# Chunk attention, window attention and feed-forward of a layer as one program

## The chip, the cores and the metric

The kernel runs on one core of one Trainium2 chip. The metric is the time of one execution on the device in microseconds (us). Engines by their short names: PE multiplies matrices (PEld is its load of weights), DVE does element work and sums along rows, ACT element-wise functions, POOL small element work, SP issues nearly all transfers (DMA). Each engine runs its own list of instructions strictly in order; one engine waits for another, or for a transfer, on a semaphore.

## The reference, cut to what matters

A network of two layers on 4096 tokens of width 256, all in float32. The first layer (long convolution and a mixture of experts) is not touched. The second has the two parts below; its feed-forward part is itself a small network of two layers, each a window attention and a gated feed-forward.

```
x = layernorm(x + chunk_attention(x))      # 16 heads, chunks of 64 tokens; a sigmoid gate on the mean of all chunks before
x = layernorm(x + inner(x))
inner: for l in (0, 1):
    h = shift_token(x)                     # half of the columns from the token before
    q, k, v = split(h @ wqkv[l])           # 8 heads of 64; q, k normalised, scaled and rotated
    x = x + softmax(q k in this and the previous window of 128 tokens) v @ wo[l]
    h = layernorm(shift_token(x)) * lg + lb
    a, g = split(h @ w1[l] + b1[l])
    x = x + (a * gelu(g)) @ w2[l] + b2[l]
```

## The kernel before

`network` calls one function for each stage. Five stages matter here, in this order: `chunk_attention`, `window_attention` of layer 0, `gated_ffn` of layer 0, `window_attention` of layer 1, `gated_ffn` of layer 1. Each opens a `Scope` with its own on-chip buffers, PSUM banks and semaphores, and a block with one program for each engine. At its end SP waits until the last result has been stored, the semaphores are cleared, and all engines meet at a barrier (`Scope.release`, L55). Only then does the next stage begin: SP issues its constants and first tiles, POOL its memsets.

`chunk_attention` and `window_attention` go over 32 tiles of 128 tokens, `gated_ffn` over 8 groups of 512. Tiles alternate between two buffers, `u` = 0 and 1. The first two and the last two tiles are written out, those between are a loop (`tile_pairs`, L72). The order within each engine is written by hand, and several tiles are in flight: in the chunk attention PE projects tile t+1 and transposes the input of tile t+2 (`turn_x`, L1345) while it works on the scores of tile t and the output of tile t-2.

SP's order in the chunk loop: load x of tile t+2, the two rows of gate values of tile t (`load_before`), the residual of tile t (`load_res`, which waits for the sum of tile t-2 on DVE), and the store of tile t-2 (which waits for ACT).

In the window attention the softmax denominators of a tile go through memory (`spread`, L219 and L223): SP stores 4 KB, waits for it, and reads it back, spread over all partitions, in two transfers of 128 KB together. DVE multiplies with them (`scale_o`, L436) in the middle of the next tile, ahead of that tile's third and fourth `mask_pair` (L418).

In `gated_ffn` the first work is `statistics` of group 0 on DVE, a power on POOL (L771), `normalise` on DVE (L853), eight transposes on PE (L921), a scaling on ACT (L805), and then the large matmuls (L940). The weights of the next stage are loaded ahead, through `prefetch`.

Of the kernel before, what the change touches and what calls it, by code (L numbers as in the profile page):

```python
# [1 line left out]

# [44 lines left out]
class Scope:  # L47


    def __init__(self, nc, stack, phase):  # L50
        self.nc, self.stack, self.phase, self.sems = nc, stack, phase, []
        stack.callback(self.release)
# [15 lines left out]
    def count(self, name, per_tile=1, by=1):  # L68
        return Count(self.sem(name), per_tile, by)

# [35 lines left out]
def window_attention(nc, layer, x_in, x_out, w_qkv, w_o, weights_in, qk_scale, rotary, ident_dram, mask_dram,  # L106
                     inv_rows, prefetch=None):
# [4 lines left out]


    with ExitStack() as stack:
        s = Scope(nc, stack, f"win{layer}")
        ident = s.sbuf("ident", [P, P])
        mask = s.sbuf("mask", [P, 3, 2, P])
        scales = s.sbuf("scales", [P, 4, HEAD_DIM])
        minus_half = s.sbuf("minus_half", [P, HEADS])
        floors = s.sbuf("floors", [P, 2, HEADS])  # L120
        x = [s.sbuf(f"x{u}", [P, DIM]) for u in (0, 1)]
        x_res = [s.sbuf(f"x_res{u}", [P, DIM]) for u in (0, 1)]
        x_shift = [s.sbuf(f"x_shift{u}", [P, P]) for u in (0, 1)]
        rot = [s.sbuf(f"rot{u}", [P, 4, HEAD_DIM]) for u in (0, 1)]
        rot_s = [s.sbuf(f"rot_s{u}", [P, 4, HEAD_DIM]) for u in (0, 1)]
        hT = [s.sbuf(f"hT{u}", [P, KT, P]) for u in (0, 1)]
        squares = s.sbuf("squares", [P, 2, INNER])
        norm2 = s.sbuf("norm2", [P, 2, HEADS])
        inv_norm = [s.sbuf(f"inv_norm{u}", [P, 2, HEADS]) for u in (0, 1)]
        by_cos = s.sbuf("by_cos", [P, 2, HEADS, HEAD_DIM])  # L130
        by_sin = s.sbuf("by_sin", [P, 2, HEADS, HEAD_DIM])
        turned = s.sbuf("turned", [P, 2, HEADS, HEAD_DIM])
        k_turned = s.sbuf("k_turned", [P, HEADS, HEAD_DIM])
        qT = s.sbuf("qT", [P, PAIRS, P])
        kT = s.sbuf("kT", [P, PAIRS, 2, P])
        v = s.sbuf("v", [P, 2, INNER])
        masked = s.sbuf("masked", [P, 2, 2, 2 * P])
        top = s.sbuf("top", [P, PAIRS, 2])
        bias = s.sbuf("bias", [P, PAIRS, 2])
        probs = s.sbuf("probs", [P, 2, 2, 2 * P])  # L140
        spare = s.sbuf("spare", [P, 2])
        total = [s.sbuf(f"total{u}", [P, HEADS]) for u in (0, 1)]
        inv_total = [s.sbuf(f"inv_total{u}", [P, HEADS]) for u in (0, 1)]
        inv_turned = [s.sbuf(f"inv_turned{u}", [HEADS, P]) for u in (0, 1)]
        inv_wide = [s.sbuf(f"inv_wide{u}", [P, PAIRS, P]) for u in (0, 1)]
        pT = s.sbuf("pT", [P, PAIRS, 4, P])
        oT = s.sbuf("oT", [P, PAIRS, P])
        y = [s.sbuf(f"y{u}", [P, DIM]) for u in (0, 1)]

        ps_qk = s.psum("ps_qk", [P, 2, INNER])  # L150
        ps_v = s.psum("ps_v", [P, INNER])
        ps_T = s.psum("ps_T", [P, 2, 4, P])
        ps_s = s.psum("ps_s", [P, 2, 2, 2 * P])
        ps_o = s.psum("ps_o", [P, PAIRS, P])
        ps_y = ps_o[:, 0:DIM // P, :].rearrange("p a b -> p (a b)")

        ident_in, const_in = s.sem("ident_in"), s.sem("const_in")
# [20 lines left out]
        with nc.Block() as block:  # L178

            @block.sync  # L180
            def _(sp):
                sp.dma_start(ident[:, :], ident_dram).then_inc(ident_in, DMA)

                def load(t, u):
                    sp.dma_start(x[u][:, :], x_in[bass.ds(t * P + 1, P), :]).then_inc(x_loaded[u], DMA)
                    sp.dma_start(x_shift[u][:, :], x_in[bass.ds(t * P, P), P:DIM]).then_inc(x_loaded[u], DMA)
                    sp.dma_start(rot[u][:, :, :], rotary[bass.ds(t * P, P), :, :]).then_inc(x_loaded[u], DMA)

                def load_res(t, u):
                    sp.dma_start(x_res[u][:, :], x_in[bass.ds(t * P + 1, P), :]).then_inc(res_loaded[u], DMA)  # L190

                def store(t, u):
                    wait(sp, y_done, t)
                    sp.dma_start(x_out[bass.ds(t * P + 1, P), :], y[u][:, :]).then_inc(y_stored[u], DMA)

                def reload(t, u):
                    wait(sp, hT_ps, t)
                    wait(sp, rot_ready, t)
                    load(t + 2, u)

                for u in (0, 1):
                    sp.sem_inc(y_stored[u], DMA)
                    load(u, u)
                    if u == 0:
# [4 lines left out]
                for u in (0, 1):  # L209
                    load_res(u, u)  # L210
                if prefetch:
                    prefetch(sp)
# [63 lines left out]
            def _(act):  # L276
# [49 lines left out]
                for a in (0, 1):  # L326
                    square(0, a)
# [2422 lines left out]
```

## Time and profile before

| | |
|---|---|
| median of 3 runs | 3081.97 us (3080.13 to 3083.39) |
| the profiled execution, its own time | 3082.12 us |
| its span, first to last instruction | 3080.3 us |
| PE busy, of the span | 2657.3 us (86%) |
| DVE busy | 1576.1 us (51%) |
| ACT busy | 1144.0 us (37%) |
| POOL busy | 577.2 us (19%) |
| mean granted PE clock, of full speed | 0.946 |
| chunk attention, first to last instruction | 1164.25 to 1456.6 us |
| window attention 0, first instruction | 1459.52 us |
| feed-forward 0, first instruction | 1997.88 us |
| window attention 1, first instruction | 2266.54 us |
| feed-forward 1, first instruction | 2804.94 us |

Busy shares are averages over the whole span, over stages with different limits. The times of the stages are those at which SP issued the first transfer of each. The 1.8 us between span and time lie outside what the trace shows.

### The profile page before, as it was taken

The page shows a single profiled execution, that of the slowest core. Times are in us where ns is not written, and L with a number is a line of the kernel's source. Part 1 is how long each engine was busy: PE and PEld are TensorE (multiplying, and loading weights), DVE is VectorE, ACT ScalarE, POOL GpSimd, SP SyncE. Part 2 cuts the span into 40 slices and gives each one's busy share as a digit, 9 for nine tenths or more (in the row PEclk, how much of TensorE's full clock was granted, in tenths as well). Part 3 has the DMA queues.
Part 4 walks back from the last instruction along what each step waited for, and adds up shares of the span by engine and source line. Part 5 has one row for each costly group of instructions (what it writes and reads, how often), then busy time and mean ns, then how long its engine had stood idle before and what let it go on. Part 6 is the DMA issues. An engine that isn't in the chain of part 4 may idle for free. (4 is left out here: it accounts for less than half of the span.)

```text
span 3080.3 us, 61053 instructions
## 1 busy us (share of the span) xinstructions
PE 2657.3 (86%) x20086; PEld 1924.0 (62%) x20087; DVE 1576.1 (51%) x4355; ACT 1144.0 (37%) x2676; POOL 577.2 (19%) x551
## 2 busy tenths in 40 slices
PE   3877785899999947997899999789979999996998
PEld 1446675899999935776555555555645555553655
DVE  4765563211111155997677777533337777773343
ACT  1660031122222224554555556411125665552111
POOL 0000030122222200111222222111112222221221
PEclk9998995799999978999999999989989999998999
DMA  2007725355555553221211111111121111111211
GB/s 59 28 24 239 225 86 168 118 185 182 177 185 178 181 172 104 63 63 60 81 52 56 56 53 51 52 56 52 34 73 56 49 53 53 56 51 51 65 55 38
DMA packets 237812, 280.25 MB, mean 91 GB/s; under 512 B 21931, under 2 KB 211716, under 8 KB 237575
## 3 DMA queue, kind: packets, MB, share of 16 engines
q1 hardware_dynamic: 213884, 241.00, 24.6%
q10 hardware_dynamic: 16906, 18.88, 2.0%
q0 software_dynamic: 6912, 18.88, 1.9%
q8 instruction: 72, 1.18, 0.1%
q14 instruction: 38, 0.30, 0.0%
HBM read 238.03 MB, written 40.67 MB: 90 GB/s over the span
## 5 line engine op out<-in xcount | busy, mean ns | idle before, releaser
L272 POOL TENSOR_TENSOR win_inv_norm<-win_norm,win_minus_half 128x8 f32<-128x8 f32 x128 | 236.0, 1863 | 728.0 <-DVE win_norm L395 728.0
L310 ACT ACTIVATE win_probs<-win_masked,win_bias,win_inv_norm 128x256 f32<-128x256 f32 x512 | 303.2, 596 | 90.6 <-DVE win_bias L424 90.6
L2435 PEld LDWEIGHTS expert_ps_h<-expert_xT,first_high 128*128 128x128 f32 x2304 | 270.5, 193 | 5.6 <-issue 2.0
L2435 PE MATMUL expert_ps_h<-expert_xT,first_high 128*128 128x128 f32 x2304 | 271.1, 276 | 1.4 <-DVE expert_xT L2399 0.8
L2454 PE MATMUL expert_ps_y<-first_low,expert_hT 128*128 x1152 | 260.4, 379 | 0.0
L418 DVE CUSTOM_DVE_ANT_0 win_masked<-win_ps_s,win_mask 128x256 f32<-128x256 f32 x512 | 196.4, 421 | 119.8 <-issue 97.0
L495 PE MATMUL win_ps_qk<-last_w_qkv,win_hT 128*128 128x512 f32 x512 | 254.6, 621 | 1.1 <-issue 1.1
L2454 PEld LDWEIGHTS expert_ps_y<-first_low,expert_hT 128*128 128x128 f32 x1152 | 213.3, 190 | 26.1
L2387 ACT ACTIVATE expert_hT<-expert_ps_h 128x512 f32<-128x512 f32 x144 | 86.1, 598 | 283.4 <-PE expert_ps_h L2435 283.4
L950 PE MATMUL ffn_ps_y<-last_w_down,ffn_hidden 128*128 128x256 f32 x768 | 174.4, 381 | 5.5 <-DVE ffn_hidden L885 5.5
L940 PE MATMUL ffn_ps_a<-ffn_hT,last_w_up 128*128 128x512 f32 (+1 forms) x384 | 178.2, 593 | 0.0
L950 PEld LDWEIGHTS ffn_ps_y<-last_w_down,ffn_hidden 128*128 128x128 f32 x768 | 143.7, 190 | 36.6 <-DVE ffn_hidden L885 11.1
L885 DVE SCALAR_TENSOR_TENSOR ffn_hidden<-ffn_ps_a,ffn_bias_up,ffn_act_g 128x512 f32<-128x512 f32 x96 | 71.8, 748 | 182.2 <-ACT ffn_act_g L820 182.2
L2399 DVE COPY expert_xT<-expert_ps_x 128x256 f32<-128x256 f32 x72 | 30.6, 425 | 255.2 <-PE expert_ps_x L2424 255.2
L820 ACT ACTIVATE ffn_act_g<-ffn_ps_g,ffn_bias_up 128x512 f32<-128x512 f32 x80 | 55.0, 687 | 285.3 <-PE ffn_ps_a L940 285.3
L550 PE MATMUL win_ps_T<-win_ident,win_probs 128*128 128x128 f32 x1024 | 159.9, 279 | 0.0
L535 PE MATMUL win_ps_s<-win_kT,win_qT 64*128 64x256 f32 x1024 | 148.1, 408 | 11.4 <-DVE win_top L418 10.6
L940 PE MATMUL ffn_ps_g<-ffn_hT,last_w_up 128*128 128x512 f32 x320 | 154.1, 605 | 3.6 <-ACT ffn_hT L805 3.6
L317 ACT COPY win_pT<-win_ps_T 128x512 f32<-128x512 f32 x256 | 148.4, 580 | 21.7 <-PE win_ps_T L550 21.6
L550 PEld LDWEIGHTS win_ps_T<-win_ident,win_probs 128*128 128x128 f32 x1024 | 116.4, 141 | 59.3 <-issue 49.0
L495 PEld LDWEIGHTS win_ps_qk<-last_w_qkv,win_hT 128*128 128x128 f32 x512 | 89.9, 195 | 89.3 <-issue 89.3
L2410 DVE COPY expert_y<-expert_ps_y 128x256 f32<-128x256 f32 x72 | 30.6, 425 | 217.8 <-PE expert_ps_y L2454 217.8
(266 smaller groups left out, 4841.3 us busy)
## 6 DMA issues: line engine op xcount, KB each, us to landing
first_high<-expert_up SPq DMA_DIRECT2D x72, 1024.0 KB, 5.1
first_low<-taps_by_start SPq DMA_DIRECT2D x32, 576.0 KB, 5.4
first_low<-taps_by_start ACTq DMA_DIRECT2D x32, 576.0 KB, 4.9
win_inv_wide<-inv_rows SPq DMA_DIRECT2D x128, 128.0 KB, 2.9
first_low<-expert_down SPq DMA_DIRECT2D x8, 1024.0 KB
first_low<-out_rows SPq DMA_DIRECT2D x16, 512.0 KB, 8.8
win_rot<-rotary SPq DMA_DIRECT2D x64, 128.0 KB, 2.1
inner<-win_y SPq DMA_DIRECT2D x64, 128.0 KB, 1.7
```

Source lines behind the costliest of these rows:

```text
L272: pool.tensor_tensor(inv_norm[u][:, a, :], norm2[:, a, :], minus_half[:, :], ALU.pow)\
L310: act.activation(probs[:, p % 2, j, :], masked[:, p % 2, j, :], ACT.Exp, bias=bias[:, p, j:j + 1], scale=inv_norm[u][:, 0, h:h + 1], accum ...
L317: act.copy(pT[:, p, :, :], ps_T[:, p % 2, :, :]).then_inc(pT_sb.sem, 1)
L418: dve.tensor_tensor_reduce(out=masked[:, p % 2, j, :], in0=ps_s[:, j, p % 2, :], in1=mask[:, which, :, :].rearrange("p a k -> p (a k)"), s ...
L495: mm = pe.matmul(ps_qk[:, a, :], hT[u][:, k, :], w_qkv[:, k, a * INNER:(a + 1) * INNER], start=(k == 0), stop=(k == KT - 1))
L535: mm = pe.matmul(ps_s[:, j, p % 2, :], qT[half, p, :], kT[half, p, :, :].rearrange("d a k -> d (a k)"), start=True, stop=True)
L550: mm = pe.transpose(ps_T[:, p % 2, n, :], probs[:, p % 2, n // 2, (n % 2) * P:(n % 2 + 1) * P], ident[:, :])
L940: mm = pe.matmul(bank[0:m, f % 2, :], w_up[:, k, cols:cols + m], hT[:, k, :], start=(k == 0), stop=(k == KT - 1))
L950: mm = pe.matmul(ps_y[:, b, (n % 2) * DIM:(n % 2 + 1) * DIM], hidden[:, f, n * P:(n + 1) * P], w_down[:, f, :], start=(f == 0), stop=(f == ...
L2387: act.activation(hT[u][:, 4 * n:4 * n + 4, :], ps_h[:, u, n, :].rearrange("p (f t) -> p f t", f=4), ACT.Gelu)\
L2435: mm = pe.matmul(ps_h[:, u, n, f * P:(f + 1) * P], w_up[u][:, k, cols], xT[u][:, k, :], start=(k == 0), stop=(k == KT - 1))
L2454: mm = pe.matmul(ps_y[:, u, 0:DIM], hT[u][:, f, :], w_down[:, bass.ds((expert * FT + f) * DIM, DIM)], start=(f == 0), stop=(f == FT - 1))
```

## The change

The stages become generators (`Stage`): each engine's program is cut at three `yield`s into its first pieces, the loop, and a last piece. `in_turn` strings them together for every engine: the first piece of stage n+1 is placed ahead of the last piece of stage n, and the next pieces behind it. `run` makes one block of several stages: chunk attention, window attention 0 and feed-forward 0 are one program, window attention 1 and feed-forward 1 another. Between these two, and at the end, semaphores are still cleared and all engines meet.

In place of the barrier stand two kinds of waits. `before.stored` lets SP load the first tiles of a stage when the tiles that they need have been stored (long before the end). `before.read(engine, bank)` lets PE write to a PSUM bank when the last reader of the stage before is through; five PSUM tensors (`banks`, eight banks in all) are now shared by all stages. The buffers of all stages lie on the chip side by side. Constants that layers share (identity, mask, the constants -0.5) are loaded or set once.

Two things change within the chunk attention. The transposes of x and of the output get a bank of their own (`ps_x`), where they shared one with the second half of the probabilities; four waits of PE go. And SP loads x of tile t+3 between the residual of tile t and the store of tile t-2, where it did so behind this store, at the head of its tile t+1.

The second half of a tile in the chunk loop on SP (the rows are: line, then destination and source; ISA and REGISTER_ALU rows are waits and addresses). Before:

```order
L1080 DMA chunk_before_v<-cum_v 64x256
L1080 ISA
L1080 DMA chunk_before_v<-cum_v 64x256
L1057 ISA
L1057 DMA chunk_x_res<-stage 128x256
L1075 ISA
L1075 DMA stage<-chunk_y 128x256
L44 REGISTER_ALU
L1053 ISA
L1053 DMA chunk_x<-stage 128x256
```

After:

```order
L1209 DMA chunk_before_v<-cum_v 64x256
L1209 ISA
L1209 DMA chunk_before_v<-cum_v 64x256
L1186 ISA
L1186 DMA chunk_x_res<-stage 128x256
L45 REGISTER_ALU
L1182 ISA
L1182 DMA chunk_x<-stage 128x256
L1204 ISA
L1204 DMA stage<-chunk_y 128x256
```

The next load of x, behind the store and its wait (L1075) before, now stands ahead of it (L1204), behind the residual.

The end of window attention 0 and the start of feed-forward 0 on SP; `inv_rows` and `win_inv_wide` are the trip of the denominators through memory, first for tile 30, then for tile 31. Before:

```order
L194 DMA inner<-win_y 128x256
L190 DMA win_x_res<-stage 128x256
L219 DMA inv_rows<-win_inv_turned 8x128
L223 DMA win_inv_wide<-inv_rows 64x4x128 x2
L194 DMA inner<-win_y 128x256
L219 DMA inv_rows<-win_inv_turned 8x128
L223 DMA win_inv_wide<-inv_rows 64x4x128 x2
L194 DMA inner<-win_y 128x256
L178 UNCONDITIONAL_BRANCH
L706 UNCONDITIONAL_BRANCH
L709 DMA ffn_x<-inner 128x4x256
```

After:

```order
L256 DMA inner<-win_y 128x256
L252 DMA win_x_res<-stage 128x256
L803 DMA ffn_x<-inner 128x4x256
L805 DMA ffn_x_shift<-inner 128x4x128
L803 DMA ffn_x<-inner 128x4x256
L805 DMA ffn_x_shift<-inner 128x4x128
L816 DMA ffn_gain<-ln_g 128x2
L817 DMA ffn_offset<-ln_b 128x2
L818 DMA ffn_bias_up<-b 128x12
L819 DMA ffn_bias_tail<-b 42x12
L820 DMA ffn_bias_down<-b 128x256
L286 DMA inv_rows<-win_inv_turned 8x128
```

Nine transfers of the feed-forward (its first two groups and five constants) now stand ahead of the trip for tile 30.

PE at the same place; `win_pT,win_v` are the values of tile 31, `win_oT` its output projection. Before:

```order
L550 MATMUL win_ps_T<-win_ident,win_probs 128x128 x4
L572 MATMUL win_ps_qk<-win_ident,win_inv_total 8x128
L550 MATMUL win_ps_T<-win_ident,win_probs 128x128 x4
L563 MATMUL win_ps_o<-win_pT,win_v 64x128 x16
L577 MATMUL win_ps_o<-last_w_o,win_oT 128x256 x4
L178 UNCONDITIONAL_BRANCH
L910 UNCONDITIONAL_BRANCH
L921 MATMUL ffn_ps_T<-ffn_ident,ffn_normed 128x128 x8
L940 MATMUL ffn_ps_g<-ffn_hT,last_w_up 128x512 x2
```

After (all PSUM tensors are now called `last_ps`):

```order
L627 MATMUL last_ps<-last_ident,win_probs 128x128 x4
L649 MATMUL last_ps<-last_ident,win_inv_total 8x128
L627 MATMUL last_ps<-last_ident,win_probs 128x128 x4
L640 MATMUL last_ps<-win_pT,win_v 64x128 x16
L1027 MATMUL last_ps<-last_ident,ffn_normed 128x128 x8
L654 MATMUL last_ps<-last_w_o,win_oT 128x256 x4
L1061 MATMUL last_ps<-ffn_hT,last_w_up 128x512 x20
L1061 MATMUL last_ps<-ffn_hT,last_w_up 106x512 x2
```

The feed-forward's first eight transposes have moved ahead of the last output projection, and the branches of the two blocks are gone.

The diff, cut to its core (lines that only move to another indentation are left out; the programs of the other engines and of `gated_ffn` get their `yield`s and `before.read`s in the same way; `before.stored` asks here for the first four chunk tiles, or the first eight window tiles):

```diff
+def in_turn(programs):
+    for n, program in enumerate(programs):
+        next(program)
+        if n:
+            finish(programs[n - 1])
+        next(program)
+        next(program)
+    finish(programs[-1])
...
 # window_attention, SP
+            if before:
+                before.stored(sp)
             for u in (0, 1):
                 sp.sem_inc(y_stored[u], DMA)
                 load(u, u)
...
+            yield
             if prefetch:
                 prefetch(sp)
             reload(0, 0)
+            yield
...
             load_res(TILES - 1, 1)
+            yield
             spread(TILES - 2, 0, TILES // 2 - 1)
...
 # window_attention, PE
+            if before:
+                before.read(pe, 1)
             turn_x(0, 0, 0)
             pe.wait_ge(weights_in, 2 * (layer + 1) * DMA)
+            if before:
+                before.read(pe, 0)
             for a in (0, 1):
                 project(0, 0, a)
+            if before:
+                before.read(pe, 3)
             project_v(0, 0)
+            yield
             turn_q(0)
...
 # chunk_attention, SP
-                def tile(t, u, i, more):
-                    if not beyond(t + 2):
-                        wait(sp, xT_ps, t)
-                        load(t + 2, u)
+        def tile(t, u):
             load_before(t, u)
             load_res(t, u)
+            if not beyond(t + 3):
+                wait(sp, xT_ps, t + 1)
+                load(t + 3, 1 - u)
             if not before(t, 2):
                 store(t - 2, u)
...
 # chunk_attention, PE: turn_x, turn_o, turn_probs
-                        wait(pe, pT_sb, t - 3)
...
-                    wait(pe, pT_sb, t + 1 if not beyond(t + 1) else t)
...
-                    if b == 1:
-                        if not before(t, 2):
-                            wait(pe, oT_sb, t - 2)
-                        wait(pe, xT_sb, t + 2 if not beyond(t + 2) else TILES - 1)
...
 # network
+            run(nc, (chunks, win, ffn(0, Scope(nc, part, "ffn0", p), win, inner[0], inner[1], a["b1"][0], a["b2"][0], a["ln_g"][0], a["ln_b"][0],
+                                      None, load_window(1))))
...
+            run(nc, (win, ffn(1, Scope(nc, part, "ffn1", p), win, inner[2], out, a["b1"][1], a["b2"][1], a["ln_g"][1], a["ln_b"][1], stage[1])))
```

## Rows read from the trace of the kernel before

**Rows 1.** Waits in the chunk loop, 1215 to 1430 us: total, times, longest.

```profile
PE chunk_ps_T L1345 <- DMA chunk_x<-stage: 17.9, 26, 1.0
```

**Rows 2.** Timeline, DVE: first instruction of chunk tiles 2, 30 and 31 (start, duration).

```profile
1200.68 1.22 DVE L1271 TENSOR_TENSOR chunk_scores<-chunk_ps_s,chunk_causal 128x1024 f32<-128x1024 f32 x1 [0.62 <-PE chunk_ps_s L1393]
...
1432.66 1.23 DVE L1271 TENSOR_TENSOR chunk_scores<-chunk_ps_s,chunk_causal 128x1024 f32<-128x1024 f32 x1 [0.20 <-PE chunk_ps_s L1393]
...
1440.34 1.22 DVE L1271 TENSOR_TENSOR chunk_scores<-chunk_ps_s,chunk_causal 128x1024 f32<-128x1024 f32 x1
```

**Rows 3.** Timeline, chunk to window 0: POOL, ACT and PE; in brackets idle time and releaser.

```profile
1453.16 0.19 POOL L1130 TENSOR_TENSOR chunk_shift<-chunk_mean_rstd,chunk_minus_one 128x1 f32<-128x1 f32 x1
...
1455.98 0.60 ACT L1199 ACTIVATE chunk_y<-chunk_res,chunk_shift,chunk_rstd 128x256 f32<-128x256 f32 x1 [1.99 <-POOL chunk_shift L1130]
...
1460.67 0.95 POOL L256 MEMSET win_v<- 128x1024 f32 x1
...
1463.92 0.45 PE L485 MATMUL win_ps_T<-win_ident,win_x 128*128 128x128 f32 x1 [11.18 <-DMA win_rot<-rotary]
...
1469.78 0.73 POOL L265 TENSOR_TENSOR win_rot_s<-win_rot,win_scales 128x256 f32<-128x256 f32 x1 [8.15 <-DMA win_mask<-window_mask]
...
1474.40 3.26 POOL L272 TENSOR_TENSOR win_inv_norm<-win_norm,win_minus_half 128x8 f32<-128x8 f32 x2 [3.89 <-DVE win_norm L395]
```

**Rows 4.** Timeline, window 0 to feed-forward 0: SP, DVE, POOL and PE.

```profile
1970.53 0.30 SPq L219 DMA_DIRECT2D inv_rows<-win_inv_turned  x1
...
1980.04 0.42 DVE L418 CUSTOM_DVE_ANT_0 win_masked<-win_ps_s,win_mask 128x256 f32<-128x256 f32 x1 [1.35 <-ACT win_probs L310]
...
1984.51 0.20 DVE L430 RECIPROCAL win_inv_total<-win_total 128x8 f32<-128x8 f32 x1 [0.66 <-ACT win_probs L310]
...
1985.36 0.29 SPq L219 DMA_DIRECT2D inv_rows<-win_inv_turned  x1
...
1990.32 0.69 DVE L436 TENSOR_TENSOR win_oT<-win_ps_o,win_inv_wide 128x512 f32<-128x512 f32 x1 [5.61 <-DMA win_inv_wide<-inv_rows]
...
1991.07 3.37 PE L577 MATMUL win_ps_o<-last_w_o,win_oT 128*128 128x256 f32 x8 [3.67 <-DVE win_oT L436]
...
2002.66 0.36 SPq L726 DMA_DIRECT2D ffn_bias_down<-b  x1
...
2002.74 0.29 DVE L836 BATCH_NORM_STATS2 ffn_stats<-ffn_x 128x6 f32<-128x128 f32 x1 [7.84 <-DMA ffn_x_shift<-inner]
...
2004.89 0.17 DVE L846 TENSOR_SCALAR ffn_var_eps<-ffn_mean_var 128x4 f32<-128x4 f32 x1
...
2007.99 1.01 POOL L771 TENSOR_TENSOR ffn_rstd<-ffn_var_eps,ffn_minus_half 128x4 f32<-128x4 f32 x1 [9.47 <-DMA ffn_bias_down<-b]
...
2015.01 3.75 PE L940 MATMUL ffn_ps_g<-ffn_hT,last_w_up 128*128 128x512 f32 x4 [1.79 <-ACT ffn_hT L805]
```

**Rows 5.** Timeline, window 1 to feed-forward 1: SP, DVE and PE.

```profile
2779.93 0.30 SPq L219 DMA_DIRECT2D inv_rows<-win_inv_turned  x1
...
2788.52 0.42 DVE L418 CUSTOM_DVE_ANT_0 win_masked<-win_ps_s,win_mask 128x256 f32<-128x256 f32 x1 [0.41 <-ACT win_probs L310]
...
2792.53 0.20 DVE L430 RECIPROCAL win_inv_total<-win_total 128x8 f32<-128x8 f32 x1 [0.64 <-ACT win_probs L310]
...
2807.76 1.20 SPq L715 DMA_DIRECT2D ffn_x_outer<-stage  x1
...
2812.44 0.36 SPq L726 DMA_DIRECT2D ffn_bias_down<-b  x1
...
2823.82 3.75 PE L940 MATMUL ffn_ps_g<-ffn_hT,last_w_up 128*128 128x512 f32 x4 [1.79 <-ACT ffn_hT L805]
```

**Rows 6.** Transfers behind feed-forwards 0 and 1: size, median us to landing.

```profile
ffn_x_shift<-inner SPq DMA_DIRECT2D x2, 256.0 KB, 5.2
...
ffn_x_outer<-stage SPq DMA_DIRECT2D x2, 512.0 KB, 6.7
```

**Rows 7.** Timeline, start of window 1: POOL's first product.

```profile
2277.34 0.72 POOL L265 TENSOR_TENSOR win_rot_s<-win_rot,win_scales 128x256 f32<-128x256 f32 x1 [8.69 <-DMA win_mask<-window_mask]
```

More of the change, by code:

```diff
@@ L1 @@
 from contextlib import ExitStack
+from dataclasses import dataclass
 import numpy as np
@@ L252, in _, with gpsimd @@
+        def gpsimd(pool):
+            for q in (rot_ready, norm_inv):
+                q.prime(pool)
+            if layer == 0:
                 pool.memset(minus_half[:, :], -0.5).then_inc(consts_set, 1)
@@ L618 @@
+        return Stage(sync, gpsimd, scalar, vector, tensor, stored, read)
+    return at_layer
 HIDDEN = DIM * 4 * 2 // 3
@@ L757, in _, with gpsimd @@
+        def gpsimd(pool):
+            for q in (rstd_done, x_biased) + ((y_rstd_done,) if final else ()):
+                q.prime(pool)
+            if layer == 0:
                 pool.memset(minus_half[:, :], -0.5).then_inc(consts_set, 1)
@@ new lines, in gpsimd, with scalar, norm_affine, group @@
+            tile_pairs(pool, GROUPS // 2, group)
+            yield
+            if final:
+                whole_block_rstd(GROUPS - 1)
+        def scalar(act):
+            for q in (hT_sb, gelu_done):
+                q.prime(act)
+            act.wait_ge(const_in, 5 * DMA)
+            def norm_affine(g):
+                wait(act, hT_ps, g)
+                wait(act, up_ps, g - 1)
+                for k in range(KT):
+                    act.activation(hT[:, k, :], ps_T[:, k, :], ACT.Identity,
+                                   bias=offset[:, k:k + 1], scale=gain[:, k:k + 1]).then_inc(hT_sb.sem, 1)
+            norm_affine(0)
+            yield
+            yield
+            def group(g, u, i, more):
+                for f in range(HT):
+                    n = rows(f)
+                    wait(act, up_ps, g, f + 1)
+                    if f < 2:
+                        wait(act, hidden_done, g - 1, f + HT - 1)
+                    else:
+                        wait(act, hidden_done, g, f - 1)
+                    g_in, g_out = g_rows(f)
+                    bias = bias_up[:, 1, f:f + 1] if f < HT - 1 else bias_tail[G_AT:G_AT + TAIL, 1, f:f + 1]
+                    act.activation(g_out, g_in, ACT.Gelu, bias=bias).then_inc(gelu_done.sem, 1)
+                if more:
+                    norm_affine(g + 1)
+            tile_pairs(act, GROUPS // 2, group)
+            yield
@@ L956 @@
+        return Stage(sync, gpsimd, scalar, vector, tensor, stored, read)
+    return at_layer
 C_HEADS = 16
```

2307 lines of the change are left out of this document (1181 added, 1126 removed).

## The prediction

> **What bounds the kernel now.** I read the shares by engine first: PE is busy for 86% of the span, so a gain must come from stretches in which PE stands still. Then the timeline around each boundary, the waits inside the chunk loop, and SP's own rows.
>
> At the boundaries the reader is to see one pattern. PE ends its last matmul, a result is stored, all engines meet, and only then do loads, sums and powers of the next stage begin. PE stood still for 11.18 us ahead of window 0 [rows 3]. Between the last denominators of window 0 (DVE, 1984.51) and the first large matmul of feed-forward 0 (PE, 2015.01) lie 30.5 us in which PE does little [rows 4]; at feed-forward 1 it is 31.3 us (2792.53 to 2823.82) [rows 5]. In this time SP waits for a store, then for 512 KB loads; DVE waits for these; POOL waits for a bias that was loaded last, although its variance had been ready since 2005.06 [rows 4].
>
> In the chunk loop PE waits for x in every tile: 17.9 us in 26 tiles, 0.69 each [rows 1]. The load of x is issued behind a store that waits for ACT.
>
> The first layer, which is over at 1164 us, is not touched. Window and feed-forward loops keep their waits; I count nothing there.
>
> **The chunk loop.** Tile 2 begins on DVE at 1200.68 and tile 30 at 1432.66: 28 tiles of 8.29 us. Tile 30 is the first for which SP has no x left to load; it takes 7.68 us (to 1440.34), and the row that ends it shows no idle time of DVE [rows 2]. That is what DVE needs with everything else in place. PE without its wait needs 8.29 - 0.69 = 7.60. In the new order x follows the residual, which comes before the end of the tile, and no longer the store, which follows ACT in the next tile; so x is there when PE asks. The removed waits for a shared bank do not appear among the waits of the loop and bring nothing by themselves. The floor is 7.68, which would give 28 x 0.61 = 17 us. At the other end part of PE's wait comes back elsewhere and 0.4 a tile remains, 11 us. With DVE and PE so close together I take 7.75: **15 us**.
>
> **Chunk to window 0.** POOL is through with tile 30 at 1453.35. Its memsets for the window now come right there: two of 0.95 and three short ones, 2.0 together by the spacing of these rows (estimate). PE transposes the first x at 1455.4 instead of 1463.92 [rows 3]: 8.5 earlier, its loads having been issued two tiles ahead. DVE's first product waited for POOL's, and this for the mask (1469.78), which is now there as well: one more us, so POOL's powers move from 1474.40 to about 1465. Then the last piece of the chunk attention is in the way. DVE sums tile 31 only behind the key product that needs these powers (3.26 us for two); POOL's three factors, ACT's normalisation, and behind it on ACT the copy of q follow. About 2.5 of the 3.2 us which that tail takes now (POOL's 1453.35 to the end of ACT's last row, 1456.58) are on the path to the scores of tile 0. 9.5 - 2.5 = **7 us**, between 4 (all of it, and a late gate row for chunk tile 30, as 13 transfers of the window stand ahead of it on SP) and 10 (none).
>
> **Window 0 to feed-forward 0.** The reciprocal of tile 31's totals ends at 1984.71. Behind it on DVE come no longer the trip through memory but the statistics, 2.4 (2002.74 to 2005.06 now). From POOL's power to the first large matmul it is 7.0 (2007.99 to 2015.01). Ahead of this matmul the output projection of tile 31 now also stands; 3.37 in its row, while PE waits 1.79 for ACT there anyway: 1.6 more. Together 11.0, the matmul at 1995.7 [rows 4]. The projection's own denominators are there in time: their trip takes 1985.36 to 1990.32, 5.0, and ends while DVE still normalises.
>
> The price: SP issues nine feed-forward transfers ahead of the trip of tile 30. They took 5.1 us, from 1997.88 (in the table above) to 2003.02, less 0.8 for the identity that is not loaded again: the trip begins at 1974.8 (1970.53 + 4.3), not at 1970.53. Alone it would end at 1979.8. But 1.5 MB stand in front of its 4 KB: the last of these loads the fourth, is issued 1.5 us after the first (three steps of the 5.1 us for ten) and takes 5.2 [rows 6], so they are in at 1977.2, about one us after the 4 KB would be alone. The product with the denominators (0.69) then ends at about 1982.3, and DVE's third mask pair, at 1980.04 before, begins **2.3 us late**; on DVE everything of tile 31 queues behind, on ACT its exponentials, on PE the transposes of probabilities. Bounds: 0.5 (no queueing) and 4.5 (both legs loaded). Matmul at 1998.0 instead of 2015.01: **17 us**, between 14 and 20.
>
> The Trainium skill ("DMA: Bandwidth & Descriptors", "Queues, rings and completion order") states that a transfer's semaphore is raised only after every earlier write of the same DMA engine has landed. It speaks against this order on SP: by it the 4 KB wait for all of the feed-forward's loads, without it the two boundaries would bring about 3 us more, 58 in all. No row here shows a small store behind large loads.
>
> **Window 1 to feed-forward 1.** The same with the outer residual, 512 KB more for each group. The transfers were issued over 7.9 us (2804.94, in the table, to 2812.80), less 1.2 for the identity: the trip of tile 30 begins at 2786.6 instead of 2779.93 [rows 5]. The last large load is issued at 2807.76, 2.8 after the first, and takes 6.7 [rows 6]: in at 2789.4, again about one us after the 4 KB alone; 1.5 us with what stands behind it. Trip over at 2793.1, product at 2793.8, third mask pair 5.3 us late (2788.52 before). Totals at 2792.73 + 5.3, plus the same 11.0: 2809.0 instead of 2823.82. **15 us**, between 11 (9 us late) and 18.
>
> **Feed-forward 0 to window 1.** The barrier stays. The identity is not issued (0.5), and POOL's product no longer waits for the mask (2277.34) [rows 7], after which the second half of the chain, from ACT's squares, decides: **1 us**, between 0.5 and 1.5.
>
> **Sum.** 15 + 7 + 17 + 1 + 15 = 55. The profiled execution took 3082.1 (span 3080.3 and 1.8 around it), the median is 3082.0: **3027 us**. All bounds at their ends give 3015 and 3042.
>
> **Rivals.**
> - *The chunk loop finds another wait.* PE's output projection shares a bank with v and waits for ACT's copies; were this next in line, the 15 us are gone: 3042. Against it: tile 30 had these waits and took 7.68 [rows 2].
> - *The trips crawl.* If both legs of the trip take the landing times of the large loads [rows 6], tile 31 is about 6 and 12 us late instead of 2.3 and 5.3: 3037. For it: the read of 128 KB could meet the same queue; against: by then the loads are in.
> - *The clock holds.* The first four large matmuls took 3.75 [rows 4, 5] after 12 to 18 us of nearly no work; taken as the lower of the clock's levels (1.2 GHz), they would take 1.9 at 2.4 GHz. With 3 to 5 us of idle time, PE may stay at 2.4 GHz and save some 3 us at each of two boundaries: 3021. Against: the projection took 3.37 after an idle 3.67 [rows 4].
> - *The loops get dearer* (the slower side). All buffers lie elsewhere and PSUM banks are shared; if conflicts cost each of the 64 window tiles 0.86 us, the 55 us are eaten, and at 1 us the time is 3091. Nothing in the rows speaks for it: every engine has the same work and waits there.
> - *Nothing moves*, were PE at work throughout; its idle 11.18 us [rows 3] excludes that nearly.
>
> **How the numbers follow.** Forecast 0.67, the other wait 0.12, the trips 0.08, the clock 0.08, dearer loops 0.03, nothing 0.02. Leaving out the last two, 3012 to 3043 takes in the first four and the bounds. About 0.2% (6 us) is what a measurement of this kernel can tell from no change; all of the first four are faster by more: faster 0.95, same 0.02, slower 0.03.
>
> **What would show it.** Right: chunk tiles of 7.7 to 7.8 us with no wait of PE for x; PE's first window transposes 2 us after POOL's factors of tile 30; DVE waiting for the denominators of tile 30 in the last tile of each window stage, 2 us and 5 us; first large matmul about 13 us after the last totals. Wrong: a new releaser in the chunk loop, the trip's wait near 10 us, or window tiles longer than before.

## The result, and the profile after

The changed kernel takes 3026.9 us (median of 4 runs, 3023.6 to 3028.8) against 3082.7 us of the kernel before beside it (3080.1 to 3088.6): a ratio of 0.9818, 95% interval 0.9803 to 0.9833. The forecast was 3027, the range 3012 to 3043. The profiled execution has a span of 3026.7 us, 53.6 less than before.

That the median agrees with the forecast to 0.1 us is luck: several terms of the sum were off, and their errors nearly cancel. The table goes through the program by the same landmarks in both traces (starts of rows; a mask pair is one of DVE's rows that write `win_masked`).

| stretch | before | after | difference | predicted |
|---|---|---|---|---|
| first layer, to the first load of chunk x | 1164.8 | 1168.9 | +4.2 | 0 |
| chunk: first load to tile 2 | 35.9 | 36.2 | +0.3 | 0 |
| chunk tiles 2 to 29 | 232.0 | 213.3 | -18.6 | -15 |
| chunk tile 30 to the first mask pair of window 0 | 48.4 | 42.2 | -6.2 | -7 |
| window 0, tile 0 to tile 29 | 464.0 | 466.4 | +2.3 | 0 |
| tile 29 to the third pair of masks of tile 31 | 35.0 | 38.5 | +3.5 | +2.3 |
| to the last reciprocal | 4.5 | 4.1 | -0.4 | 0 |
| to the first large matmul of feed-forward 0 | 30.5 | 10.6 | -20.0 | -19.3 |
| to POOL's power for group 1 | 16.3 | 14.3 | -2.0 | 0 |
| to the power for group 7 | 184.7 | 184.7 | 0.0 | 0 |
| to the first mask pair of window 1 | 72.3 | 70.6 | -1.7 | -1 |
| window 1, tile 0 to tile 29 | 466.3 | 466.7 | +0.3 | 0 |
| tile 29 to the third pair of masks of tile 31 | 34.0 | 41.6 | +7.6 | +5.3 |
| to the last reciprocal | 4.0 | 4.3 | +0.3 | 0 |
| to the first large matmul of feed-forward 1 | 31.3 | 9.3 | -22.0 | -20.3 |
| to the power for group 1 | 16.3 | 14.4 | -2.0 | 0 |
| to DVE's last row | 234.5 | 234.5 | 0.0 | 0 |

The first row is not the change's: over all profiles of this study the first load of chunk x was issued between 1162.1 and 1170.1 us, in code that none of the kernels changes. Without it the change gave 58.4 us up to DVE's last row. The other rows compare one profile with one: stretches at the stage boundaries differ by up to 2.6 us between kernels of this study that have the same order of instructions there, so only what is clearly larger is the change's for certain.

The busy time of each engine in four stretches of the changed kernel: the chunk loop, the 15 us ahead of feed-forward 0's first large matmul, and the first group of each feed-forward. Columns: from and to, length, then busy time and number of instructions of each engine, granted PE clock, busy share of the DMA engines, GB/s.

```profile
core 0: us, PE busy (x) PEld busy (x) DVE busy (x) ACT busy (x) POOL busy (x), PEclk, DMA share, GB/s
1205.09:1418.43 213.34, 211.75 (x2590) 176.52 (x2588) 206.35 (x448) 131.49 (x335) 34.93 (x109) 1.00 0.22 67
1965.00:1980.00 15.00, 10.73 (x65) 9.03 (x66) 7.83 (x38) 6.25 (x15) 3.36 (x2) 0.77 0.09 28
1980.12:1994.39 14.27, 14.27 (x35) 6.37 (x34) 4.82 (x18) 3.00 (x5) 0.00 (x0) 1.00 0.46 156
2771.57:2785.92 14.35, 14.35 (x34) 6.46 (x35) 4.79 (x18) 3.44 (x5) 1.89 (x2) 1.00 0.03 10
```

The same of the kernel before (chunk loop, the 14 us ahead of the first large matmul, first group):

```profile
1200.68:1432.66 231.98, 213.41 (x2581) 175.18 (x2578) 210.65 (x448) 133.03 (x335) 35.16 (x109) 1.00 0.20 62
2001.00:2015.00 14.00, 1.94 (x8) 1.59 (x9) 4.38 (x22) 1.67 (x3) 3.36 (x2) 0.50 0.78 243
2015.01:2031.26 16.25, 16.25 (x34) 7.25 (x35) 4.40 (x17) 3.45 (x5) 0.01 (x1) 0.88 0.00 0
```

In the chunk loop PE was at work for 92% (213.41 of 231.98) and is now for 99%; among its waits there, x no longer appears. Ahead of the large matmuls PE had 1.94 us of work in 14 and the clock stood at its lower level (0.50, 1.2 GHz); now it has 10.73 in 15, the clock is up before the large matmuls begin (1.00, 2.4 GHz), and the first group is 2.0 us shorter.

Chunk attention to window 0 in the changed kernel, which answers to [rows 3]: DVE's product with the gate values of chunk tile 30, POOL's last factor for this tile, its last memset, PE's first transposes, the first powers, and the last row of the chunk attention.

```profile
1431.85 0.43 DVE L1445 TENSOR_TENSOR chunk_o_cross<-chunk_before_v,chunk_cross 128x256 f32<-128x256 f32 x1 [1.41 <-DMA chunk_before_v<-cum_v]
...
1440.11 0.19 POOL L1272 TENSOR_TENSOR chunk_shift<-chunk_mean_rstd,chunk_minus_one 128x1 f32<-128x1 f32 x1
...
1441.28 0.95 POOL L324 MEMSET win_kT<- 128x1024 f32 x1
...
1442.28 0.48 PE L562 MATMUL last_ps<-last_ident,win_x 128*128 128x128 f32 x1 [4.46 <-POOL win_kT L324]
...
1451.46 3.43 POOL L338 TENSOR_TENSOR win_inv_norm<-win_norm,win_minus_half 128x8 f32<-128x8 f32 x2 [8.43 <-DVE win_norm L471]
...
1456.57 0.60 ACT L1343 ACTIVATE chunk_y<-chunk_res,chunk_shift,chunk_rstd 128x256 f32<-128x256 f32 x1 [5.43 <-POOL chunk_shift L1272]
```

The transposes begin 2.0 us after POOL's factors, behind its memsets, as forecast. POOL's last factor itself comes later than before: 21.7 us after the start of tile 30, where it was 20.5. The difference lies in PE's transposes of this tile's output, its projection and the copy between them, which take 3.27 us at a granted clock of 0.50 (first line, changed kernel) and took 2.07 at 1.00 (second line, before; columns as above):

```profile
1434.58:1437.85 3.27, 2.76 (x8) 1.46 (x6) 1.57 (x6) 0.86 (x2) 0.19 (x1) 0.50 0.14 45
1448.83:1450.90 2.07, 1.61 (x10) 1.08 (x8) 1.57 (x6) 0.37 (x1) 0.00 (x0) 1.00 0.18 63
```

Window 0 to feed-forward 0, which answers to [rows 4]: SP's first feed-forward load and the trip of tile 30's denominators, DVE's product with them, the third mask pair, the last reciprocal, POOL's power, PE's output projection and first large matmuls.

```profile
1952.47 0.39 SPq L803 DMA_DIRECT2D ffn_x<-inner  x1
...
1957.89 0.29 SPq L286 DMA_DIRECT2D inv_rows<-win_inv_turned  x1
...
1961.33 1.25 SPq L290 DMA_DIRECT2D win_inv_wide<-inv_rows  x2
...
1964.84 0.69 DVE L512 TENSOR_TENSOR win_oT<-last_ps,win_inv_wide 128x512 f32<-128x512 f32 x1 [4.89 <-DMA win_inv_wide<-inv_rows]
...
1965.46 0.42 DVE L494 CUSTOM_DVE_ANT_0 win_masked<-last_ps,win_mask 128x256 f32<-128x256 f32 x1
...
1969.57 0.19 DVE L506 RECIPROCAL win_inv_total<-win_total 128x8 f32<-128x8 f32 x1
...
1972.66 1.01 POOL L868 TENSOR_TENSOR ffn_rstd<-ffn_var_eps,ffn_minus_half 128x4 f32<-128x4 f32 x1 [17.15 <-DVE ffn_var_eps L947]
...
1977.67 2.61 PE L654 MATMUL last_ps<-last_w_o,win_oT 128*128 128x256 f32 x8
...
1980.12 10.46 PE L1061 MATMUL last_ps<-ffn_hT,last_w_up 128*128 128x512 f32 x24
```

Window 1 to feed-forward 1, which answers to [rows 5], the same rows:

```profile
2741.81 0.38 SPq L803 DMA_DIRECT2D ffn_x<-inner  x1
...
2750.60 0.29 SPq L286 DMA_DIRECT2D inv_rows<-win_inv_turned  x1
...
2753.84 1.24 SPq L290 DMA_DIRECT2D win_inv_wide<-inv_rows  x2
...
2757.35 0.69 DVE L512 TENSOR_TENSOR win_oT<-last_ps,win_inv_wide 128x512 f32<-128x512 f32 x1 [8.05 <-DMA win_inv_wide<-inv_rows]
...
2762.26 0.19 DVE L506 RECIPROCAL win_inv_total<-win_total 128x8 f32<-128x8 f32 x1
...
2771.57 6.68 PE L1061 MATMUL last_ps<-ffn_hT,last_w_up 128*128 128x512 f32 x15
```

The new wait of DVE for the denominators of tile 30 is in both: 4.89 and 8.05 us, where 2 and 5 were forecast. The second part of the trip (read issued to DVE's product) takes 3.51 and 3.51. The first part, from the issue of the 4 KB store to the issue of the read, takes 3.44 and 3.24.

### The profile page after: what moved, and what is told of

It is laid out like the page before. It is cut to its first block and busy times, and to the rows that moved or that the text cites. A ratio compares the mean times of both kernels' runs of the same rounds, so it can differ in the third digit from the quotient of the medians.

```text
span 3026.7 us, 60870 instructions
## 1 busy us (share of the span) xinstructions
PE 2655.9 (88%) x20086; PEld 1929.4 (64%) x20087; DVE 1570.7 (52%) x4355; ACT 1142.5 (38%) x2676; POOL 568.3 (19%) x545
## 5 line engine op out<-in xcount | busy, mean ns | idle before, releaser
L1061 PE MATMUL last_ps<-ffn_hT,last_w_up 128*128 128x512 f32 (+1 forms) x704 | 304.8, 592 | 0.1
L494 DVE CUSTOM_DVE_ANT_0 win_masked<-last_ps,win_mask 128x256 f32<-128x256 f32 x512 | 196.2, 420 | 120.5 <-issue 99.1
L572 PE MATMUL last_ps<-last_w_qkv,win_hT 128*128 128x512 f32 x512 | 253.3, 619 | 1.2 <-issue 0.7
L1061 PEld LDWEIGHTS last_ps<-ffn_hT,last_w_up 128*128 128x128 f32 (+1 forms) x704 | 132.5, 188 | 162.8 <-issue 162.0
L2603 PEld LDWEIGHTS expert_ps_y<-first_low,expert_hT 128*128 128x128 f32 x1152 | 213.3, 190 | 26.1
L1045 PE MATMUL last_ps<-last_w_down,ffn_hidden 128*128 128x256 f32 x768 | 174.4, 381 | 5.5 <-DVE ffn_hidden L993 5.5
L1045 PEld LDWEIGHTS last_ps<-last_w_down,ffn_hidden 128*128 128x128 f32 x768 | 143.7, 190 | 36.6 <-DVE ffn_hidden L993 11.1
L627 PE MATMUL last_ps<-last_ident,win_probs 128*128 128x128 f32 x1024 | 160.4, 280 | 0.0
L612 PE MATMUL last_ps<-win_kT,win_qT 64*128 64x256 f32 x1024 | 147.1, 406 | 10.9 <-DVE win_top L494 10.5
L391 ACT COPY win_pT<-last_ps 128x512 f32<-128x512 f32 x256 | 148.3, 579 | 21.6 <-PE last_ps L627 21.5
L627 PEld LDWEIGHTS last_ps<-last_ident,win_probs 128*128 128x128 f32 x1024 | 116.6, 142 | 59.4 <-issue 48.8
```

Source lines behind the costliest of these rows:

```text
L391: act.copy(pT[:, p, :, :], ps_T[:, p % 2, :, :]).then_inc(pT_sb.sem, 1)
L494: dve.tensor_tensor_reduce(out=masked[:, p % 2, j, :], in0=ps_s[:, j, p % 2, :], in1=mask[:, which, :, :].rearrange("p a k -> p (a k)"), s ...
L572: mm = pe.matmul(ps_qk[:, a, :], hT[u][:, k, :], w_qkv[:, k, a * INNER:(a + 1) * INNER], start=(k == 0), stop=(k == KT - 1))
L612: mm = pe.matmul(ps_s[:, j, p % 2, :], qT[half, p, :], kT[half, p, :, :].rearrange("d a k -> d (a k)"), start=True, stop=True)
L627: mm = pe.transpose(ps_T[:, p % 2, n, :], probs[:, p % 2, n // 2, (n % 2) * P:(n % 2 + 1) * P], ident[:, :])
L1045: mm = pe.matmul(ps_y[b][:, (n % 2) * DIM:(n % 2 + 1) * DIM], hidden[:, f, n * P:(n + 1) * P], w_down[:, f, :], start=(f == 0), stop=(f == ...
```

## Experiments

Each is compared with the kernel before on the same chip; stretches are those of the table.

**The order on SP alone.** The kernel before with the new place of chunk x, and nothing else (the core of it; for this the first two and the last four tiles are written out around the loop):

```diff
-                def tile(t, u, i, more):
-                    if not beyond(t + 2):
-                        wait(sp, xT_ps, t)
-                        load(t + 2, u)
+                wait(sp, xT_ps, 0)
+                load(2, 0)
+                def tile(t, u):
                     load_before(t, u)
                     load_res(t, u)
+                    if not beyond(t + 3):
+                        wait(sp, xT_ps, t + 1)
+                        load(t + 3, 1 - u)
                     if not before(t, 2):
                         store(t - 2, u)
...
```

> The kernel before, with SP's new order in the chunk loop alone: x of tile t+3 is loaded behind the residual and ahead of the store; the shared PSUM bank, its four waits and all barriers stay. If the load order is what the chunk loop gained from: tiles 2 to 29 take 213 to 215 us in place of 232.0 (7.6 to 7.7 each), PE's wait for x is gone, the whole is about 18 us faster, 3064. If the bank of its own carries part of it (the second half of the probabilities waits in this kernel for ACT's copy of x, and the transposes of x for the copies of the probabilities): tiles stay above 7.9 us, the gain is 5 to 11 us, 3072 to 3078.

Measured: 3063.5 us, ratio 0.994 (0.992 to 0.9961). Tiles 2 to 29 take 213.4 us. Busy times in that stretch:

```profile
1200.44:1413.87 213.43, 211.78 (x2590) 176.55 (x2588) 206.45 (x448) 131.56 (x335) 35.00 (x109) 1.00 0.22 67
```

They are those of the changed kernel. The place of one load brings the whole gain of the chunk loop.

**The bank alone.** The changed kernel with x loaded behind the store again (the edit above backwards).

> The changed kernel with the old order of SP in the chunk loop: x of tile t+2 is loaded behind the store of tile t-3, at the head of tile t; the bank of its own stays. If the load order is all: tiles return to 8.2 to 8.3 us with PE waiting for x in each, tiles 2 to 29 take 230 to 232 us, the whole is 18 us slower than the changed kernel, 3045. If the bank carries part: tiles of 7.8 to 8.1, 3032 to 3040.

Measured: 3045.7 us in one run; tiles 2 to 29 take 230.6 us. PE's wait for x in 25 tiles (total, times, longest) and the busy times:

```profile
PE last_ps L1490 <- DMA chunk_x<-stage: 16.3, 25, 0.9
```

```profile
1204.90:1435.49 230.59, 213.38 (x2580) 175.12 (x2578) 210.39 (x448) 133.00 (x335) 35.20 (x109) 1.00 0.20 62
```

The bank of its own with its four waits less is worth at most 1.4 us (232.0 to 230.6), and nothing once x is early (213.4 with the shared bank, 213.3 without it).

**The trip first.** In the changed kernel SP issues the trip of tile 30 before it turns to the feed-forward:

```diff
             load_res(TILES - 1, 1)
-            yield
             spread(TILES - 2, 0, TILES // 2 - 1)
+            yield
             store(TILES - 2, 0)
```

> The changed kernel, with the trip of tile 30's denominators through memory ahead of the feed-forward's first loads on SP, at both window stages. If the trip was late because it stood behind these loads: from the first mask pair of tile 29 to the third of tile 31 it takes 35 and 34 us again, in place of 38.5 and 41.6; no wait of DVE for the denominators of tile 30 over 1 us; the loads, issued 3 to 4 us later, are still there before the statistics; 3.5 + 7.6 = 11 us faster than the changed kernel, 3016. If the loads then meet the reads of the trip or come too late for the statistics: half of that, 3021, with a wait of DVE for the feed-forward's x.

Measured: 3016.2 us (5 runs), ratio 0.979 (0.9767 to 0.9813). Tile 29 to the third mask pair of tile 31 takes 34.0 us in both windows. SP's trips and DVE's products:

```profile
1950.49 0.30 SPq L286 DMA_DIRECT2D inv_rows<-win_inv_turned  x1
...
1957.95 0.69 DVE L512 TENSOR_TENSOR win_oT<-last_ps,win_inv_wide 128x512 f32<-128x512 f32 x1
...
2736.94 0.29 SPq L286 DMA_DIRECT2D inv_rows<-win_inv_turned  x1
...
2744.42 0.69 DVE L512 TENSOR_TENSOR win_oT<-last_ps,win_inv_wide 128x512 f32<-128x512 f32 x1
...
2750.38 0.29 SPq L286 DMA_DIRECT2D inv_rows<-win_inv_turned  x1
2753.15 1.24 SPq L290 DMA_DIRECT2D win_inv_wide<-inv_rows  x2
...
2756.73 0.69 DVE L512 TENSOR_TENSOR win_oT<-last_ps,win_inv_wide 128x512 f32<-128x512 f32 x1 [0.30 <-DMA win_inv_wide<-inv_rows]
```

DVE no longer waits for tile 30. At window 1 part is given back: from the last reciprocal to the first large matmul it is 12.1 us instead of 9.3. The loads now stand ahead of the trip of tile 31, whose store takes 2.77 us (2750.38 to 2753.15, 1.22 in the changed kernel), but this is not in the way: DVE's product with it ends at 2757.42, and PE, which needs it for the output projection, is at the feed-forward's eight transposes until 2758.26. POOL's power comes 0.5 us later, waiting for the bias. The other 2.3 us are the clock on these transposes and the projection behind them. The stretch from the first transpose to the first large matmul, in the changed kernel, in this one, and in one with the order of the changed kernel (the second of "The window tiles" below); columns as above:

```profile
2768.71:2771.57 2.86, 2.79 (x17) 2.26 (x17) 0.53 (x2) 1.69 (x3) 2.78 (x2) 1.00 0.00 0
2756.53:2761.67 5.14, 5.14 (x16) 4.43 (x17) 0.69 (x1) 2.73 (x3) 4.68 (x2) 0.50 0.01 3
2762.84:2767.99 5.15, 5.15 (x17) 4.39 (x18) 0.50 (x1) 2.73 (x3) 4.68 (x2) 0.50 0.01 3
```

It takes 2.86 us at a clock of 1.00 and 5.14 or 5.15 at 0.50; just ahead of it PE had stood still for 2.8 us in the first kernel and for 4.1 and 3.9 in the others. So the 9.3 us of the changed kernel are the low end: in the kernels with its order here, the stretch behind the last reciprocal takes 9.0 to 10.6 us at window 0 and 9.3 to 11.9 at window 1. By the stretches the two windows gain 4.2 and 5.1 us, 9.3 of the 11 expected; against the other kernels of that order it would be 8.1 to 11.4.

**Issues without bytes.** As the trip first, but nine loads of 1 KB into an unused buffer ahead of it:

```diff
+            for n in range(9):
+                sp.dma_start(small[:, n, :], mask_dram[:, 0, 0, 2 * n:2 * n + 2]).then_inc(small_in, DMA)
             spread(TILES - 2, 0, TILES // 2 - 1)
             yield
...
```

> As the kernel with the trip first, but SP issues nine loads of 1 KB each into an unused buffer ahead of the trip of tile 30, where the changed kernel has its nine to eleven feed-forward loads: the same number of issues and nearly no bytes. If issuing alone makes the trip late: nine issues of 0.43 us, the trip 3.9 us later; third mask pair of tile 31 at 38.5 us after the first of tile 29 at window 0 as in the changed kernel. If the bytes in the queue make part of it: the store of 4 KB takes 1.2 us until the read is issued, in place of 3.4 and 3.2; third mask pair at about 36.3 and 35.4, so that some 2.2 us at window 0 and some 6 us at window 1 (where the issues themselves were slower, about 1 us each) are due to the bytes.

Measured: 3016.5 us in one run; tile 29 to the third mask pair of tile 31 takes 36.8 us in both windows. The nine issues, the seventh of them by itself, the trip, and DVE's product at window 0:

```profile
1945.02 5.74 SPq L311 DMA_DIRECT2D win_small<-window_mask  x9
1947.88 1.93 SPq L311 DMA_DIRECT2D win_small<-window_mask  x1
1950.86 0.30 SPq L288 DMA_DIRECT2D inv_rows<-win_inv_turned  x1
...
1952.14 1.24 SPq L292 DMA_DIRECT2D win_inv_wide<-inv_rows  x2
...
1955.83 0.69 DVE L517 TENSOR_TENSOR win_oT<-last_ps,win_inv_wide 128x512 f32<-128x512 f32 x1 [3.24 <-DMA win_inv_wide<-inv_rows]
```

The nine issues took 5.74 us here, but not evenly: eight took 0.43 to 0.45 each and one 1.93 (1.45 at window 1); what held it up the trace doesn't show. With the trip behind them the third mask pair is 2.8 us later (34.0 to 36.8) in each window. The store of 4 KB then takes 1.28 and 1.40 until the read, against 3.44 and 3.24 behind the real loads. What the real loads cost beyond these nine is 1.7 us at window 0 (36.8 to 38.5) and 4.9 at window 1 (36.75 to 41.62); some 2.2 and 6 were expected. At window 0 that is the store, since the issues are no slower (5.42 us from the first load to the trip, 5.84 with the small ones). At window 1 it is the issues too, eleven in 8.79 us where nine small ones took 5.36. Without such loads ahead of them the stores of tiles 30 and 31 take 1.2 to 1.8 us. So a small store that is issued behind 1.5 to 2.5 MB of loads on the same queue is reported 1.5 to 2.2 us later. This fits the rule of the Trainium skill ("DMA: Bandwidth & Descriptors", "Queues, rings and completion order") that a semaphore's increment lands only after earlier writes of the same DMA engine; that it is this and not the queue's order of work itself, no run here tells apart.

**One barrier back.** The changed kernel, with feed-forward 0 in a block of its own behind a barrier:

```diff
-            run(nc, (chunks, win, ffn(0, ...)))
+            run(nc, (chunks, win))
+            nc.all_engine_barrier()
+            run(nc, (ffn(0, ...),))
```

> The changed kernel with the barrier between window 0 and feed-forward 0 put back, and nothing else. If the boundary is worth what the two traces say: from the last reciprocal of window 0 to the first large matmul 30 us in place of 10.6, the trip of tile 30 early again (3.5 us), the first four large matmuls 3.75 us at the lower clock and the first group 2 us longer: 3027 + 19.5 - 3.5 + 2 = 3045. If the gain came from shared constants or other buffers and not from the barrier: under 3035. If the clock at the start of the feed-forward doesn't hang on the idle time ahead of it, the first four take 1.9 here too.

Measured: 3046.2 us in one run. From the last reciprocal of window 0 to the first large matmul it is 30.4 us, tile 29 to the third mask pair 34.0, the first group 16.5. POOL's power and the first large matmuls, then the busy times of the 16 us ahead of them and of the first group:

```profile
1989.29 1.01 POOL L868 TENSOR_TENSOR ffn_rstd<-ffn_var_eps,ffn_minus_half 128x4 f32<-128x4 f32 x1 [10.51 <-DMA ffn_bias_down<-b]
...
1996.30 21.26 PE L1061 MATMUL last_ps<-ffn_hT,last_w_up 128*128 128x512 f32 x44 [1.79 <-ACT ffn_hT L904]
```

```profile
1980.00:1996.00 16.00, 1.94 (x8) 1.57 (x8) 4.37 (x22) 1.40 (x2) 3.35 (x2) 0.50 0.78 233
1996.30:2012.79 16.49, 16.49 (x34) 7.25 (x35) 4.40 (x17) 3.45 (x5) 0.00 (x1) 0.87 0.00 0
```

With the barrier all of [rows 4] is back: POOL waits for the bias that was loaded last, PE has 1.94 us of work in 16, the clock is at its lower level (0.50), and the first group pays 2.2 us for it. So at this boundary the gain and the clock's 2 us are the barrier's, together with the order that it forces; at feed-forward 1, where the traces show the same, it was not put back.

**Memsets ahead.** POOL's five memsets for window 0 are issued at the head of the chunk attention (its program of window 0 is begun before that of the chunk attention).

> The changed kernel with POOL's five memsets for window 0 at the head of the chunk attention. If the first transposes of window 0 wait for them, as the trace of the changed kernel says: 2.0 us less from chunk tile 30 to the first mask pair (42.2 to 40.2), 3025. If the tail of the chunk attention (tile 31's sums and factors) sets the start of window 0: 42.2 stays, 3027.

Measured: 3025.0 us (4 runs), ratio 0.9809 (0.9794 to 0.9824), which does not stand apart from the changed kernel by itself. The stretch from chunk tile 30 to the first mask pair does: 39.3 us instead of 42.2.

```profile
1439.53 0.19 POOL L1277 TENSOR_TENSOR chunk_shift<-chunk_mean_rstd,chunk_minus_one 128x1 f32<-128x1 f32 x1
...
1440.27 0.30 PE L567 MATMUL last_ps<-last_ident,win_x 128*128 128x128 f32 x1 [3.04 <-ACTq L37]
```

PE begins 0.6 us after the end of POOL's factor and no longer 2.0. The rest of the 2.9 lies ahead of this gap: POOL's factor itself comes 20.1 us after the start of tile 30 and not 21.7, with the clock at 1.00 on PE's transposes and projection ahead of it, where it was 0.50. The stretch takes 41.2 to 43.3 us in the other kernels that merge these two stages; in the one at 41.2 the clock is at 1.00 there too, and against that one the memsets are worth 1.9.

**Four stages as one program.** The barrier moved: chunk attention alone, then both windows and both feed-forwards in one program.

```diff
-            run(nc, (chunks, win, ffn(0, ...)))
+            run(nc, (chunks,))
...
-            run(nc, (win, ffn(1, ...)))
+            run(nc, (win, ffn0, win1, ffn(1, ...)))
```

> Window 0, feed-forward 0, window 1 and feed-forward 1 as one program, the chunk attention alone ahead of a barrier. If a removed barrier is worth what the other boundaries show: chunk to window 0 back to about 48 us (6 lost); feed-forward 0 to window 1, 70.6 us from the last power to the first mask pair now, loses the store, the meeting and the loads, 8 to 12 us: the whole 2 to 6 us faster than the changed kernel, 3021 to 3025. If the feed-forward's end is bound by its own last matmuls and the window's start by its own chain: 3033.

Measured: 3018.6 us (4 runs), ratio 0.9788 (0.9773 to 0.9803), faster than the 3021 to 3025 expected. Chunk to window 0 takes 50.7 us (8.5 lost, 6 expected; why it is more than the 48.4 of the kernel before was not looked into); feed-forward 0 to window 1 takes 55.2 instead of 70.6 (15.4 gained, 8 to 12 expected).

**Both.** The same with the trip first.

> The same with the trip of tile 30 ahead of the feed-forward's loads. If the two gains add: 11 us faster than the kernel with four stages in one program, 3010 to 3014, and faster than the changed kernel by 13 to 17. If they share a cover: 3016 or more.

Measured: 3005.8 us (5 runs), ratio 0.9749 (0.9735 to 0.9762): the fastest kernel of this study, faster than the expected 3010 to 3014. PE at the end of feed-forward 0 and DVE's first mask pair:

```profile
2218.03 0.27 PE L562 MATMUL last_ps<-last_ident,win_x 128*128 128x128 f32 x1
...
2219.08 3.67 PE L572 MATMUL last_ps<-last_w_qkv,win_hT 128*128 128x512 f32 x8 [0.66 <-ACT win_hT L357]
...
2224.30 5.34 PE L1045 MATMUL last_ps<-last_w_down,ffn_hidden 128*128 128x256 f32 x24
...
2232.68 0.42 DVE L494 CUSTOM_DVE_ANT_0 win_masked<-last_ps,win_mask 128x256 f32<-128x256 f32 x1 [1.43 <-issue]
```

The window's transposes and projections stand ahead of the last 24 matmuls of the feed-forward, and these cover the norms and powers of the window's first tile. My expectation had counted the store, the meeting and the loads, but not this cover.

**The window tiles.** In the changed kernel every second tile of both window loops takes 16.10 us where it took 15.99. POOL's program was moved by three and by two more small memsets, in a second kernel by seven and by six more.

> The changed kernel with POOL's program moved by small memsets into an unused buffer ahead of the first tile of each window: three at window 0, two more at window 1, so that POOL's loops stand three and five instructions further on. If the 0.1 us that every second window tile became dearer (16.10 in place of 15.99) come from where POOL's loop stands in its program: one or both windows return to 15.99, tiles 2 to 29 to 432.2 us. If they come from the shared PSUM banks or the buffers: 16.10 and 434 in both.

> The same with seven memsets at window 0 and six more at window 1 (seven and thirteen instructions further on). Expected as for the run before; if both positions give 16.10 in both windows, POOL's position is not what does it.

Measured: 3026.4 and 3025.0 us in one run each; 16.10 and 434 us in both windows of both. It is not where POOL's loop stands, as far as these positions show.

## Why the prediction was right, step by step

**The chunk loop** brought 18.6, not 15. The mechanism was right. Mis-sized was the tile: I took DVE's 7.68 of tile 30 as the floor and went up to 7.75; it became 7.62 (213.3 over 28 tiles). PE's 7.60, in the same paragraph, was the better number: the loop now runs with PE at 99%.

**Chunk to window 0** brought 6.2 of 7. Counted from POOL's last factor of tile 30, its powers came 9.9 us earlier (forecast 9.5), and the tail of the chunk attention took 2.5 of it back (forecast 2.5), which leaves 7.4. The 1.2 that are missing from these are that factor's own delay, with the lower clock on PE (0.50); no term of the sum had it. The late gate row, which the prediction had put in its lower bound, is there (DVE waits 1.41 us for it) but not in the way: DVE's sum is ready 0.7 us before PE begins on it. In two of the other kernels PE does wait for this sum, 0.4 and 0.6 us. That the transposes stand behind POOL's memsets is seen in the trace and by the kernel with the memsets ahead.

**Window 0 to feed-forward 0** brought 16.8 of 17 (3.5 - 0.4 - 20.0, before rounding). The chain behind the last reciprocal was 10.6, forecast 11.2 (the prediction's last paragraph says about 13 behind the last totals, which does not follow from its sum). The price of the trip was too small, 2.3 against 3.5; its own steps (over at 1979.8 alone, one us for the loads, 0.69 for the product) give 1981.5 and so 1.5, not 2.3. Both its parts were: SP issued the nine transfers in 5.4 us and not in 4.3 (1952.47 to 1957.89; the gain alone took 1.40, the other small loads 0.37 to 0.43), and the store behind them took 3.44, where it took 1.76 in the kernel before and takes 1.23 for tile 31: 1.7 to 2.2 us more, where I had given it one.

**Window 1 to feed-forward 1** brought 14.1 of 15: 7.9 late by the last reciprocal, forecast 5.3, but 9.3 behind it, forecast 11.2: the output projection, taken at 3.37 us, took 1.89, as the clock was at 1.00 on it. In other kernels with this order it was not, and the stretch took up to 11.9. SP's eleven issues took 8.8 us and not 6.7.

**Feed-forward 0 to window 1**: 1.7 of 1.

**Two things were in no term of the sum.** The clock: the rival that gave it 3 us at two boundaries, with a chance of 0.08, came true with 2.0 each; at feed-forward 0 the barrier put back takes it away again. What spoke against it, a projection of 3.37 us, did not decide it: the transposes and the projection take 4.18 us at a clock of 0.62 at feed-forward 0 and 2.86 at 1.00 at feed-forward 1, and the large matmuls behind them run at 1.00 in both. And the window loops are dearer by 1.7 and 1.9 us (tiles 2 to 29: 432.1 and 432.2, now 433.9 and 434.1), 0.06 a tile on average where the slower rival needed 0.86. Longer window tiles were among the prediction's signs of being wrong, and in this small measure that sign is there. The cause of the dearer tiles stays open. It is not POOL's position, and not the shared banks as such: with four stages in one program window 0 is at 432.1, and with the barrier ahead of feed-forward 0 window 1 is at 432.4, with the same banks and the same order of instructions in the loop. In such a tile POOL's power begins 0.06 us later behind the same row of DVE, and DVE's product with it 0.11 later.

In the sum 55 became 58.4: chunk loop 3.6 and clock 4.0 more, window loops (with their first tiles) 2.6, the trips about 3.5 less, partly made good behind the last reciprocal. The first layer's 4.2 us of scatter brought the profiled run back near the forecast. That is luck, and so is the agreement of the median: the mechanisms were right, but several sizes were off by 1 to 4 us, in both directions.

## What to carry to other kernels

Read the gain of a removed barrier as a chain from the last result that the next stage needs to its first large matmul, 30 us to 10 here, and then look at what has been moved ahead of the last tile on each queue: nine and eleven loads in front of one 4 KB store cost 3.5 and 7.6 us, and moving one line gave 9.3 of them back. Before a difference of one or two us between two such stretches is explained, compare the granted clock in them. A load that is issued behind a store waits for whatever the store waits for; issued ahead of it, one line was worth 18 us in 28 tiles, without any merging. Where stages are merged, put the boundary that stays where the next stage has least of its predecessor's work to hide behind; moving it here gained 15.4 us and cost 8.5.

## What the runs showed of the hardware

An issue on SP was not a constant: of nine loads of 1 KB in a row eight took 0.43 to 0.45 us and one 1.93; behind four large loads the gain of 1 KB took 1.40 (at 1954.56) and the small loads after it 0.37 to 0.43. A 4 KB store's time to its reader's issue was 1.2 to 1.8 us for tiles 30 and 31 without large loads ahead of it, and 3.2 to 3.4 behind 1.5 to 2.5 MB of loads. The same transposes and projection ahead of feed-forward 1 took 2.86 us at a granted clock of 1.00 and 5.15 at 0.50, in two kernels with the same order there. In the chunk loop the same 448 instructions of DVE are busy for 210.65 us when PE waits for x and 206.35 when it doesn't; why was not looked for.
